# A graph network layer on one core: ScalarE's evacuation ahead of the first blanks, its weight loads spread over a chunk, and VectorE's minimum right behind the maximum

**Profile.** How to read it: one execution, slowest core, us unless ns; L and a number is a source line. 1 busy time by engine, 2 the same in 40 slices (tenths; PEclk the granted TensorE clock), 3 DMA queues, 4 the chain that set the end, 5 groups by cost and what they waited for, 6 DMA issues and landing times.

```text
span 3995.3 us, 83936 instructions
## 1 busy us (share of the span) xinstructions
PE 3087.5 (77%) x26848; PEld 1830.6 (46%) x26848; DVE 3138.9 (79%) x6059; ACT 1776.8 (44%) x4120; POOL 2245.8 (56%) x2221
## 2 busy tenths in 40 slices
PE   0054588787878779999878599999977699999876
PEld 0022344343446644455447345545456355555464
DVE  6597588887888778888878588888877688888775
ACT  4302234444444635555435445555445345554444
POOL 6302437777775037777763137777761167777750
PEclk9996798898989989999999799999989899999987
DMA  7002677777786145555662245556660355556640
GB/s 208 16 0 71 226 252 243 236 248 247 255 276 232 33 136 183 174 181 192 202 225 80 66 153 180 171 184 198 209 228 18 108 177 184 172 190 204 207 162 33
DMA packets 237971, 675.66 MB, mean 169 GB/s; under 512 B 83870, under 2 KB 101002, under 8 KB 234826
## 3 DMA queue, kind: packets, MB, share of 16 engines
q1 hardware_dynamic: 126673, 426.42, 32.2%
q0 software_dynamic: 78400, 192.26, 15.7%
q10 hardware_dynamic: 32618, 54.15, 3.9%
HBM read 523.47 MB, written 153.60 MB: 169 GB/s over the span
## 4 chain that ended last, share of the span: by engine, by line
PE 24%; issue 23%; DVE 20%; POOL 13%; DMA 11%; ACT 5%; ACTq 3%; DVEq 1%; POOLq 0%; SPq 0%
PE bank L1867 11%; POOL rows L926 10%; DMA rows<-table,lists 9%; PE bank L1855 5%; PE bank L1952 3%; DVE scr L1434 3%; DVE scr L1423 2%; DVE accL L1502 2%; POOL accL L882 1%; PE bank L1937 1%; DVE accL L1498 1%; DVE RE L1213 1%; DVE scr L1421 1%; POOL accL L969 1%; DMA accL<-in_dst,scr 1%
## 5 line engine op out<-in xcount | busy, mean ns | idle before, releaser
L926 POOL DMA_INDIRECT rows<-table,lists x1828 | 1860.2, 1018 | 887.3 <-issue 508.2
L1867 PE MATMUL bank<-RE,split 125*64 125x482 bf16 x15600 | 1781.5, 379 | 245.0 <-ACT scr L631 239.7
L1867 PEld LDWEIGHTS bank<-RE,split 125*64 125x64 bf16 x15600 | 912.9, 113 | 1012.7 <-ACT scr L631 261.9
L648 ACT ACTIVATE bank<-bank 128x964 f32<-128x964 f32 (+1 forms) x676 | 625.8, 926 | 1120.8 <-DVE scr L1423 802.9
L1855 PE MATMUL bank<-RE,split 127*64 127x482 bf16 x7800 | 922.3, 373 | 188.9 <-DVE scr L1432 93.5
L1423 DVE TENSOR_TENSOR scr<-scr,bank 128x964 f32<-128x964 f32 x624 | 693.5, 1111 | 165.1 <-PE bank L1855 149.4
L667 ACT ACTIVATE split<-rows,masks 128x128 f32<-128x128 f32 x1828 | 596.5, 390 | 484.9 <-DMA rows<-table,lists 300.7
L1855 PEld LDWEIGHTS bank<-RE,split 127*64 127x64 bf16 x7800 | 444.3, 111 | 576.8 <-DVE scr L1434 112.0
L1434 DVE TENSOR_TENSOR scr<-scr,bank 128x964 f32<-128x964 f32 x624 | 692.3, 1109 | 6.6 <-ACT bank L648 4.0
L1497 DVE TENSOR_TENSOR accL<-accL,rows 128x192 f32<-128x192 f32 (+2 forms) x664 | 225.4, 339 | 251.1 <-DMA rows<-table,lists 248.1
L1502 DVE TENSOR_TENSOR accL<-accL,split 128x384 f32<-128x384 f32 (+2 forms) x664 | 345.3, 520 | 6.0 <-ACT split L667 4.8
(11 more groups left out here) (292 smaller groups left out, 2658.5 us busy)
## 6 DMA issues: line engine op xcount, KB each, us to landing
RE<-ohd SPq DMA_DIRECT2D x395, 602.5 KB
RE<-by_chunk SPq DMA_DIRECT2D x130, 602.5 KB
ohd<-RE SPq DMA_DIRECT2D x130, 602.5 KB, 4.2
rows<-table,lists POOLq DMA_INDIRECT x1828
left<-accL POOLq DMA_DIRECT2D x20, 1280.0 KB
dense_d<-scr ACTq DMA_DIRECT2D x104, 241.0 KB
split<-dense_d ACTq DMA_DIRECT2D x16, 625.0 KB, 6.2
table<-accL SPq DMA_DIRECT2D x18, 448.0 KB
```

The source lines that it names most:

```text
L648: nc.scalar.activation(got, got, ACT.Abs).then_inc(S["g_abs"], 1)
L926: nc.gpsimd.indirect_dma_start(ring[:, b * GC + k, :], None, table, bass.IndirectOffsetOnAxis(ap=lists[:, c:c + 1], axis=0)).then_inc(col_ ...
L1867: ins = nc.tensor.matmul(SB[h * D:(h + 1) * D, 0:CH], split[0:NP, k, q, h * D:(h + 1) * D], columns_of(k, NP), start=k == 0 and q == 0, st ...
```

**Timings so far.**

| what | us |
|---|---|
| median of 3 runs | 3985.97 |
| lowest and highest | 3982.54, 3998.06 |
| the profiled execution | 3997.34 |
| its span | 3995.3 |
| DVE busy in the span | 3138.9 (79%) |
| PE busy in the span | 3087.5 (77%) |
| POOL busy in the span | 2245.8 (56%) |
| ACT busy in the span | 1776.8 (44%) |

**Reference program.**

```python
def _pna_layer(h, src, dst, WM, bM, WU, bU, g_t, b_t, Wmix, bmix, g_o, b_o):
    msg = jnp.concatenate([h[src], h[dst]], axis=1) @ WM + bM
    s = segment_sum(msg, dst)                 # also the sum of msg * msg
    mx = segment_max(msg, dst); mn = segment_min(msg, dst)
    agg = jnp.concatenate([mean, mx, mn, std, var, s], axis=1)
    h_neigh = jnp.concatenate([agg, agg * amp, agg * att], axis=1)
    hu = (jnp.concatenate([h, h_neigh], axis=1) @ WU + bU) / sqrt(n)
    hm = leaky_relu(_batchnorm(hu, g_t, b_t) @ Wmix + bmix, 0.01)
    return relu(_batchnorm(hm + h, g_o, b_o)) + h
```

**Change tried.** There are five edits.

- **Weights.** `load_weights` goes from ahead of chunk 0 to chunk 1: in each step one part of it, two DMAs of it, and in the last step one, behind ScalarE's blanks of that step and ahead of its masks.
- **Evacuation.** At a chunk's start `evacuate(c-1)` stands ahead of `turn_blanks(c, 0)`.
- **Minimum.** In a step VectorE runs the maximum, in layer 0 a compare, then the minimum of the step before, and all column groups of the step behind both. Before, half of the groups stood between maximum and minimum.
- **Span.** In layer 0 the groups are spread over tiles 80 to 630.
- **The bound.** VectorE makes `tallest` ahead of the first split parts and reduces the falls within them; TensorE multiplies for it ahead of `sums(0)`, and the second product goes to bank 3. The first products wait for the written row alone, the second ones for `lower`.

```diff
-FIRST_SPAN = (100, 622)
+FIRST_SPAN = (80, 630)
...
-                def load_weights(l):
-
-                    wait(act, "w_free", l + 1)
+                def load_weights(part):
+
+
+                    if part == 0:
+                        wait(act, "w_free", l + 1)
...
+                    if part == len(PAIRS) + 9:
+                        nc.scalar.dma_start(W[:, W_BM:W_BM + D], bM[ds(l, 1), :].to_broadcast([P, D])).then_inc(S["w_rest"], 16)
+                        return
                     for h in range(2):
...
-                load_weights(l)
                 for c in range(NCH):
...
                     for i in range(QUADS):
+                        if c > 0 and i == 0:
+                            evacuate(c - 1)
                         turn_blanks(c, i)
                         if c == 0 and i >= QUADS - 3:
                             clear_sums(i - QUADS + 3)
                         if c > 0 and i == 0:
-                            evacuate(c - 1)
                             cross_halves(c - 1)
                         if c > 0 and i == 2:
                             store_chunk(c - 1)
+                        if c == 1:
+                            load_weights(i)
...
+                        if m == 0 and some == (1,):
+                            row_of_falls()
...
+                        tall()
                         parts(0)
...
+                            if i > 0:
+                                least_of(n, i - 1)
                             for g, part in due.get(at // 2, []):
                                 column_group(g, part)
-                            if i > 0:
-                                least_of(n, i - 1)
                             if i < QUADS - 1:
                                 for g, part in due.get(at // 2 + 1, []):
                                     column_group(g, part)
...
-                            if i == 0:
-                                wait(pe, "t_ev", (l + 1) * BATCHES)
                         if first and i == 1:
                             wait(pe, "split_done", finished(l, 0))
+                            wait(pe, "t_ev", (l + 1) * BATCHES)
...
                         if first and i == 0:
+                            wait(pe, "raise_st", l * 16 + 16)
+                        if first and i == 1:
                             wait(pe, "raise_v", (l + 1) * RAISING)
-                            wait(pe, "raise_st", l * 16 + 16)
...
                     if first:
+                        bound_down()
                         arrived(0)
                         sums(0)
                         bound_up()
```

More of the change, by code:

```diff
@@ L699, in load_weights @@
-                        for c, pair in enumerate(PAIRS):
+                        if part < 3:
+                            o, v = ((W_BB, WM[ds(l, 1), 64:128, :]), (W_U0, WU[ds(l, 1), 0:64, :]), (W_MIX, Wmix[ds(l, 1), :, :]))[part]
+                            nc.scalar.dma_start(W[r, o + 64 * h:o + 64 * h + 64], one(v)).then_inc(S["w_rest"], 16)
+                        elif part < 3 + len(PAIRS):
+                            c = part - 3
                             agg_w = WU[ds(l, 1), 64:64 + 3 * AGGS * D, :].rearrange("l (s k f) n -> (l k f) s n", s=3, k=AGGS)
-                            k0 = pair[h] * D
+                            k0 = PAIRS[c][h] * D
@@ L702, in load_weights @@
                             nc.scalar.dma_start(W[r, W_U + c * 192:W_U + (c + 1) * 192].rearrange("p (s n) -> p s n", s=3),
-                                         agg_w[k0:k0 + D, :, :]).then_inc(S["w_rest"], 16)
-                        with nc.allow_non_contiguous_dma(reason="one value per partition"):
-                            for o, v in ((C_BMIX, bmix), (C_GT, gamma_t), (C_BT, beta_t), (C_GO, gamma_o), (C_BO, beta_o), (C_BU, bU)):
+                                                agg_w[k0:k0 + D, :, :]).then_inc(S["w_rest"], 16)
+                        else:
+                            o, v = ((C_BMIX, bmix), (C_GT, gamma_t), (C_BT, beta_t), (C_GO, gamma_o), (C_BO, beta_o), (C_BU, bU))[part - 3 - len(PAIRS)]
+                            with nc.allow_non_contiguous_dma(reason="one value per partition"):
@@ L1396, in parts, with tall, row_of_falls @@
                         ins.then_inc(S["split_done"], 1)
[L1397 to L1401 removed]
                         if m == 0 and some == (1,):
[L1403 to L1405 removed]
                             wait(dve, "raise_ps", l * 2 + 2)
[L1407 removed]
+                            nc.vector.tensor_scalar(lower, bank[3][:, 0:1], -1.0, None, ALU.mult).then_inc(S["raise_v"], 1)
+                def tall():
+                    wait(dve, "h_next", (l + 1) * BATCHES)
+                    nc.vector.tensor_reduce(height, heights[:, :], AX.X, ALU.max).then_inc(S["raise_v"], 1)
+                    wait(dve, "raise_v", l * RAISING + 1)
+                    nc.vector.tensor_scalar(tallest[:, :], height, MARGIN, None, ALU.mult).then_inc(S["raise_v"], 1)
+                def row_of_falls():
+                    wait(dve, "raise_ps", l * 2 + 1)
+                    falls = bank[0][0:1, 0:P].rearrange("p (a f) -> p f a", a=2).unsqueeze(1).to_broadcast([1, 2, D, 2])
+                    nc.vector.tensor_reduce(raise_row[:, :].rearrange("p (c f) -> p c f", c=2), falls, AX.X, ALU.max).then_inc(S["raise_v"], 1)
                 def quad(i):
@@ L1889, in bound_up @@
                 def bound_up():
-                    bound_down()
                     wait(pe, "raise_v", l * RAISING + 3)
-                    nc.tensor.matmul(bank[1][:, 0:1], raise_row[:, :], unit[:, :], start=True, stop=True).then_inc(S["raise_ps"], 1)
+                    wait(pe, "t_ev", (l + 1) * BATCHES)
+                    nc.tensor.matmul(bank[3][:, 0:1], raise_row[:, :], unit[:, :], start=True, stop=True).then_inc(S["raise_ps"], 1)
                 if stored:
```

15 lines of the change are left out of this document (1 added, 14 removed).

**After the run.** Change in run time: -3.1%.

The changed kernel takes 3868.05 us in the median of four runs (3858.78 to 3873.50), the kernel before 3988.34 beside it. The ratio is 0.969 with a 95% interval of 0.967 to 0.972: 120 us less. The forecast was 3826 with a range of 3785 to 3895, so sign and range held. 40 of the 160 us that the sum promised are missing. The profiled execution took 3864.91 us (span 3862.8), 132 us less than the profiled one of before.

What follows compares the result with a forecast made beforehand. GpSimd's gather stream was taken to bound the middle chunks. Weights 89.1, stream waits 37, layer 0's first join 27 and the other first joins 7 made 160 us off 3997.3: 3837, less 11.4 for the median, 3826; range 3785 to 3895.

Steps and rivals of the forecast that it cites:

- What bounds the kernel: Middle chunks: GpSimd's gather stream is narrowly the bound; 570 of layer 3's 584 us pass at its own pace.
- Weights: Layer starts: loads ahead of the first blanks are an uncovered wait; moving them to chunk 1 gains 89.1 us.
- the rival of a clogged ScalarE: Chunk 1: issues of 2 us each exceed ScalarE's free 24 us by 26 a layer; time 3930, chance 0.05.
- The evacuation: Chunk turns: TensorE's sums wait for an evacuation queued behind blanks; moved ahead of them, that stop goes.
- both edits of the stream: Gather streams: evacuation and minimum together take only waiting, 19 us in layer 0 and 18 in the others, 37 in all.
- The minimum: VectorE's steps: minimum right behind the maximum, same instructions and durations, no new wait; costed at nothing alone.
- The stream of layer 0: Layer 0, first join to last gather: 38 us of its 662 are waiting, of which half, 19, goes.
- slower gathers: Rival, layers 1 to 3: a denser VectorE makes each gather 0.05 us longer, losing 67 us; time 3893, chance 0.07.
- Layers 1 to 3: The three later layers: gains from weight pauses, 6 us of stream waiting each, and 7 us for earlier first joins.
- the sum's term for the first joins: Chunk 1 of layers 1 to 3: 3 us less 1 for the issues, taken as 2.3 in the mean, 7 together.
- The end of layer 0: Layer 0, after the last gather: 13 us to the last join and 26 more to the node part both stay.
- The bound's edits: Layer start: first products come some 3 us forward, but ScalarE's table parts end as before; gain zero.

Runs made afterwards that it cites:

- cmp_behind_min: The changed kernel with layer 0's compare moved from ahead of the minimum to behind it, next to the joins: 3853.6 us, ratio 0.966 to the kernel before.

**Why the prediction was right, and where it failed.**

**What bounds the kernel: right.** GpSimd's stream sets the middle of a layer. Where the gathers of layer 0 took 20 us less by an exchange of order (`cmp_behind_min`), the node part came 17 us earlier.

**Weights: right in kind, 11 us high alone.** 89 forecast, 78 measured alone; in the changed kernel the starts moved by 24.4 and by the whole of the three pauses. The rival of a clogged ScalarE did not come: chunk 1 of layers 1 to 3 took 45.5 to 45.8 us, with 55 as the forecast's sign of being wrong. One wait grew in chunk 1: the compares of layer 0 waited 7.3 us there for their tiles' loads, where it was 2.3 before. I take this for the 6 us by which the first gather after the ring came short of the forecast's 51; it wasn't tested.

**The evacuation: the place right, the sentence "so the stop goes, and nothing new is put ahead of it" wrong.** The forecast looked at the blanks and not at what ScalarE does last in the chunk before, step 12's masks, which wait for gathers. They are ahead of it, and half of TensorE's wait stayed; moving the evacuation ahead of them took away half of what was left (115 to 56 us). What the edit is worth alone, 44 us, is the size of what the forecast gave both edits of the stream (37).

**The minimum: the step that failed.** The forecast costed it "at nothing alone, between 0 and the waits that are left", a bound with no loss in it. It measured a loss of 8 us alone and 33 in the changed kernel, some 11 of them in layer 0 and 14 in the other three. Two arguments were given and both left something out. "The same instructions with the same durations" is true of VectorE and says nothing of GpSimd: the order decides which of its gathers start within SBUF work, 237 instead of 206 in layer 0. And "a late gather no longer holds up a minimum" leaves out the joins of the whole step, which then come in one block; ScalarE's masks waited 477 us for gathered rows with the early minimum and 384 with the old one. That the block is the reason was not tested apart.

**The stream of layer 0: a term of the wrong sign.** 19 us of its 38 of waiting were to go. 10 went (38.4 to 28.1), and the gathers took 18 more, so the stream grew by 8. With it came one of the forecast's own signs of being wrong: layer 0's node part began at 1206.5, later than 1180. With the old minimum it is 7 less waiting and 2 more for the gathers. So even without the failed step this term was put too high; the forecast's mistake is to have taken waits away without asking what a busier VectorE does to the gathers. It had the mechanism as a rival ("slower gathers") and looked for it in layers 1 to 3, where it did not come (0.984 to 0.998 in the two kernels); it came where compares stand, in layer 0.

**Layers 1 to 3: right as a sum.** 90 forecast, 95 measured. In the sum's term for the first joins "3 less the 1 us" is 2 a layer and not the 2.3 that it takes, 1 us in all. The stream's waits fell from 13 or 14 to 7 in each, the 6 that were forecast.

**The end of layer 0: right.** From the last gather's end to the node part it took 39.2 us before and 39.7 after.

**The bound's edits: right** at zero: 3869.0 without them, 3868.1 with them.

Had the minimum been left where it was, the forecast of 3826 would have met 3835. That would have been luck in part, since a stream of layer 0 that was put 15 us too short stands against layers 1 to 3 that gave 14 more than the 90.

**What to carry to other kernels.**

An exchange of two instructions on VectorE is not free because their durations stay: where GpSimd issues gathers, count which of them start inside VectorE's instructions with both ends in SBUF, before and after. Putting maximum and minimum together, which read PSUM, gave 14 us where the compare moved behind them in layer 0. It is no rule: in layers 1 to 3, which have no compares, the same neighbourhood cost 14 us against columns between the two. Before an instruction is put ahead of another, read what stands last on that engine in the stage before; a wait in a queue is inherited. And measure edits that came together one by one and one out: an edit that cost 8 us alone hid 33 in the bundle.

**What the runs showed of the hardware.**

- A gather issued by GpSimd takes 0.94 us. One that starts in a row of VectorE's instructions within SBUF mostly ends some 0.82 us behind the end of one of them: of 237 in the changed kernel's layer 0, 155 behind the last that was left and 42 behind an earlier one. It took up to 2.31 us in this kernel and 2.70 in the one with the compare behind the minimum. Joins in float32 with two SBUF inputs hold it, and so does the bf16 compare with one. Beside maximum and minimum, which have an operand in PSUM, alone none of the changed kernel's gathers took over 0.98.
- A compare of 0.92 us that begins during a gather also lengthens it, up to 1.43 us; joins of 0.35 to 0.56 us don't (82 gathers, none over 0.95), and with compares a fifth as wide none of the gathers that start clear of SBUF work is over 0.98.
- An issue of a small transfer costs ScalarE mostly 0.47 to 0.65 us between its other work, 13.3 to 15.2 us for the 25 of a layer, where the first of the batch ahead of the blanks took 1.99 behind the table's stores.
